# A backward trellis whose steps are counted from a copy: units one block later, fewer filler products

## The chip, the cores and the metric

The kernel runs on one core of a Trainium2 chip, as one launch. The metric is the device time of a run in microseconds (us), from its start to its end. The engines are PE (TensorE, with PEld for its weight loads), DVE (VectorE), ACT (ScalarE), POOL (GpSimd) and SP (SyncE). The kernel before took 1491.21 us, the median of 3 runs (1491.05 to 1492.65).

## The reference

```python
def _align_one(small, large):                 # small = ctx, 1024 x 512; large = layernorm(x), 1024 x 512
    D = _pairwise_euclidean(small, large)     # 1024 x 1024
    R = _dtw_cost(D)                          # r = d + min(up, left, diag), row by row
    i_idx, j_idx, valid = _backtrack(R, T_small, T_large)   # one path from (1023, 1023) to (0, 0)
    contrib = small[i_idx] * valid[:, None]
    return jnp.zeros((T_large, d)).at[j_idx].add(contrib)   # rows of ctx, summed along the path
...
x = x + vmap(_align_one)(ctx_1024, layernorm(x))            # batch of 4
xn = layernorm(x)                                           # then a gated feed-forward
xr = mu_r * xn + (1 - mu_r) * x_prev; xk = mu_k * xn + (1 - mu_k) * x_prev
return x + sigmoid(xr @ W_r.T) * (square(relu(xk @ W_k.T)) @ W_v.T)
```

The path through the 1024 by 1024 table is found backwards, step by step. For each row i of `small` the path covers a range of columns j, so the expansion is a product of a 0/1 matrix (row i marks its range of j) with the rows of ctx.

## The kernel before

**Forward and backward half.** The 128 partitions are 4 batches times 32 segments of 32 columns (`SEG, W`). A skewed sweep runs over `NT` = 1120 steps on DVE, four instructions a step, up to about 700 us. The backward half then runs the 1120 steps the other way, two DVE instructions a step: a scan (L1167) that writes row t - 1 of `ring` from row t and the stored choices, and a shuffle (L1171) that hands the edge to the next segment. The ring holds `RING` = 128 rows, two blocks of `TB` = 64 steps; blocks are numbered k = 17 down to 0 and i = 17 - k counts them in order of time. A row of the ring is non-zero where the path may still pass.

**Counting a block.** When DVE has finished a block (`bwd_block`), ACT writes the signs of its rows, one row further back, into `left`, which lies behind `ring` in the same region (L727, or L730 and L731). PE then adds up the 32 columns of both with 32 products by an fp16 identity (L963): a moving operand of 128 columns takes from each of 64 rows of the ring and of `left` one 16-bit value, 34 values (68 bytes) apart. Only then is the block's half of the ring free: PE raises `ring_free` (L967), and DVE waits for it at the 61st step of the next block (L1164 to 1166). ACT takes the sums out and rounds them in three instructions (L735, L740, L742), and SP writes them to `count_scratch` (L417).

**Stages and units.** Blocks 12, 8, 4 and 0 end a stage (`STAGE_BLOCK`). SP reads the counts of 256 rows back, skewed (L428); PE sums over segments (`row_counts`, L936, L937; L934 in the last stage); the result gives for each row the first and last column of its range (`path`, L748). A unit is 256 rows of one batch; there are 16, and the first 12 (`EARLY`) are worked in the backward half. For a unit ACT builds the 0/1 matrix in 2 times 3 steps of 1024 columns (`path_part`, L707, L709, L711), PE multiplies it with the high and low part of ctx, 8 outputs of 4 products each (`early_expand`, L951), ACT takes the outputs from PSUM into `estage` (`take_early`, L719), and POOL issues two DMAs that add the halves onto `acc` in SBUF (L524). While ACT takes the outputs of one unit it builds the matrix of the next; only the first of each stage is built by itself. The 4 last units come after the backward half (`expand`, L988), and then the feed-forward, which PE works through to the end.

**What sets the order.** Every engine has its own program, written out by hand. In block k ACT copies, waits for the count, rounds, and then works on a unit if `UNIT_AT` names one for the block: units 0 to 3 in blocks 12 to 9, units 4 to 7 in 8 to 5, units 8 to 11 in 4 to 1. So the unit of a stage block waits for the whole way of its counts through DRAM. PE runs filler products on `identw` (`busy`, L829) behind each unit (22) and around the row sums of each stage (18 and 14).

Of the kernel before, what the change touches and what calls it, by code (L numbers as in the profile page):

```python
# [6 lines left out]
FP16 = mybir.dt.float16  # L7
FP8 = mybir.dt.float8e5
FP8E4 = mybir.dt.float8e4
FP32R = mybir.dt.float32r  # L10
# [4 lines left out]
P = 128  # L15
# [16 lines left out]
INSIDE = 2.0**15  # L32
# [20 lines left out]
UC = 2  # L53
# [4 lines left out]
UNIT_AT = {STAGE_BLOCK[u // B] - u % B: u for u in range(EARLY)}  # L58
# [19 lines left out]
def dtw_ffn_kernel(nc, x, ctx_in, w_r, w_k, w_v, mu_r, mu_k, out):  # L78
    with ExitStack() as es:
# [63 lines left out]
        cmid = sb("cmid", [P, TB])  # L143
# [38 lines left out]
        both = part(reg_b, 22720, 2 * pitch, "p (q t w) -> p q t w", FP16, q=2, t=RING)  # L182
        left = both[:, 1]
# [63 lines left out]
        left_ready = sem("left_ready")  # L247
        ring_free = sem("ring_free")
# [72 lines left out]
        def _(sp):  # L321
# [88 lines left out]
            for k in reversed(range(NBLK)):  # L410
# [5 lines left out]
                sp.wait_ge(cnt_rounded, 2 * (i + 1))  # L416
                sp.dma_start(cnt_h[:, :, TB * k:TB * k + LEN[k]], cnt[:, k % 2, :, 0:LEN[k]])\  # L417
                  .then_inc(cnt_written[k % 2], 16)
                if k in STAGE_BLOCK:
# [5 lines left out]
                    for b in range(B):  # L425
                        src = bass.AP(cnt_scr.tensor, SEG * b * NT + SKEW * (SEG - 1) + P * STAGES[stage],
                                      [[NT - SKEW, SEG], [P * NT, 2], [1, P * UC]])
                        sp.dma_start(cun[SEG * b:SEG * b + SEG], src).then_inc(cun_loaded, 16)  # L428
# [6 lines left out]
        def _(pool):  # L435
# [53 lines left out]
            r = (NT - 1) % RING  # L489
# [60 lines left out]
        def _(act):  # L550
# [170 lines left out]
            for k in reversed(range(NBLK)):  # L721
# [4 lines left out]
                if k % 2:  # L726
                    act.activation(left[:, at:at + n, 1:W + 1], ring[:, at - 1:at - 1 + n, 1:W + 1], ACT.Sign)\  # L727
                       .then_inc(left_ready, 1)
                else:
                    act.activation(left[:, 0:1, 1:W + 1], ring[:, RING - 1:RING, 1:W + 1], ACT.Sign)  # L730
                    act.activation(left[:, 1:n, 1:W + 1], ring[:, 0:n - 1, 1:W + 1], ACT.Sign).then_inc(left_ready, 1)  # L731
                act.wait_ge(cnt_in_psum, i + 1)
                if i:
                    act.wait_ge(cnt_rounded, 2 * i)
                act.activation(cmid[:, 0:n], ps[k % 2][:, 0:n], ACT.Identity, bias=magic[:, 0:1], scale=1.0 / INSIDE)\  # L735
                   .then_inc(cnt_taken, 1)
# [555 lines left out]
```

## Time and profile before

| | |
|---|---|
| median of 3 runs | 1491.21 us |
| the profiled execution | 1489.5 us |
| its span, first to last instruction | 1487.8 us |
| DVE busy | 1273.2 us (86%) |
| PE busy | 1085.4 us (73%) |
| ACT busy | 598.6 us (40%) |
| POOL busy | 181.9 us (12%) |
| mean granted clock of TensorE | 0.806 |

The times in rows are microseconds from the span's start, and durations in the page's part 5 are nanoseconds. DVE's share is the mean of a first part in which it hardly rests and a last part in which PE sets the pace. Waits are read from the timelines, where `[7.51 <-PE ps L963]` means that the engine stood idle for 7.51 us until PE's instruction of line 963 released it. A granted clock of 0.50 is TensorE at 1.2 GHz, 1.00 is 2.4 GHz.

### The profile page before, as it was taken

Reading aid. Unit: us, or ns where it says so; the run is one execution under the profiler, and the core shown is the slowest. Engines: PE = TensorE matmul, PEld = TensorE weight load, DVE = VectorE, ACT = ScalarE, POOL = GpSimd, SP = SyncE. Lnnn points to the kernel's source line nnn. Section 1 sums busy time; section 2 is a strip of 40 time slices with the busy share of each in tenths; the row PEclk is TensorE's granted clock in tenths of the full one; section 3 lists DMA queues with packets and bytes.
Section 4 is the critical chain, followed back from the end, with each engine's and each line's share of the span. In section 5 each row is a group of like instructions: output and inputs, shape, how many; then the busy total and the mean of one; then the engine's idle time right before and its main releaser. Section 6 shows DMA issues by size and latency. Waiting matters only on the chain.

```text
span 1487.8 us, 21239 instructions
## 1 busy us (share of the span) xinstructions
PE 1085.4 (73%) x4573; PEld 705.7 (47%) x4590; DVE 1273.2 (86%) x9613; ACT 598.6 (40%) x926; POOL 181.9 (12%) x191
## 2 busy tenths in 40 slices
PE   6879999846634434430223799899899899999998
PEld 4663343312211113330112456455465688888887
DVE  6689999999999999999999979779582688687673
ACT  4334544334233332210011455544562355555553
POOL 4000000000000000000000011001001234443342
PEclk9888999987867666565555778878878999999999
DMA  8337654546569887463201177477467001010001
GB/s 304 41 44 131 149 131 93 114 72 122 77 159 219 233 226 158 72 179 114 77 20 32 39 178 165 98 175 177 91 149 163 1 29 58 29 58 29 22 22 43
DMA packets 199105, 159.67 MB, mean 107 GB/s; under 512 B 149152, under 2 KB 154272, under 8 KB 195904
## 3 DMA queue, kind: packets, MB, share of 16 engines
q1 hardware_dynamic: 171728, 73.61, 24.0%
q0 software_dynamic: 8048, 42.49, 12.4%
q10 hardware_dynamic: 19200, 42.21, 8.5%
q14 instruction: 92, 0.75, 0.2%
q8 instruction: 37, 0.61, 0.2%
HBM read 80.84 MB, written 52.28 MB: 89 GB/s over the span
## 4 chain that ended last, share of the span: by engine, by line
DVE 51%; PE 33%; ACT 10%; issue 4%; DMA 1%; SPq 0%; POOL 0%; ACTq 0%; POOLq 0%; DVEq 0%
DVE rrow L1130 18%; PE ps L1006 16%; DVE rrow L1126 10%; PE ps L963 6%; DVE reg_b L1134 4%; DVE reg_b L1138 4%; DVE reg_b L1167 4%; DVE mrow L1123 4%; PE ps L951 4%; DVE reg_b L1171 3%; PE ps L988 2%; ACT slot L711 2%; ACT work L707 2%; ACT work L709 2%; PE ps L829 1%
## 5 line engine op out<-in xcount | busy, mean ns | idle before, releaser
L1167 DVE TENSOR_TENSOR_SCAN reg_b<-reg_b 128x33 fp8e4<-128x33 bf16 x1120 | 324.8, 290 | 55.8 <-PEq L967 53.7
L1130 DVE TENSOR_TENSOR_SCAN rrow<-mrow,rrow,reg_b 128x33 f32<-128x33 f32 x1120 | 320.2, 286 | 0.0
L872 PE MATMUL ps<-reg_a,reg_b 128*128 128x512 f32 x448 | 214.2, 622 | 17.1 <-ACT reg_b L613 16.3
L963 PE MATMUL ps<-reg_b,identb 128*128 128x128 f16 (+1 forms) x576 | 129.8, 399 | 130.9 <-ACT reg_b L727 82.8
L1123 DVE TENSOR_TENSOR mrow<-rrow 128x32 f32<-128x32 f32 x1120 | 216.1, 193 | 0.6
L1171 DVE STREAM_SHUFFLE reg_b<-reg_b 128x1 bf16<-128x1 bf16 x1120 | 169.6, 151 | 0.1
L1126 DVE STREAM_SHUFFLE rrow<-rrow 128x1 f32<-128x1 f32 x1120 | 169.4, 151 | 0.2 <-issue 0.2
L963 PEld LDWEIGHTS ps<-reg_b,identb 128*128 128x128 f16 x576 | 67.8, 120 | 192.0 <-issue 51.1
L872 PEld LDWEIGHTS ps<-reg_a,reg_b 128*128 128x128 f32 x448 | 83.8, 197 | 113.8 <-issue 97.9
L626 ACT ACTIVATE reg_b<-reg_b,magic 128x2048 bf16<-128x2048 f16 (+1 forms) x18 | 35.2, 1958 | 216.1 <-DVEq L1122 201.3
L951 PE MATMUL ps<-slot 128*128 128x512 f32 x384 | 112.3, 460 | 12.3 <-ACT slot L711 9.6
L1138 DVE TENSOR_TENSOR reg_b<-mrow,rrow 128x64 fp8e5<-128x64 f32 x560 | 113.3, 202 | 0.0
L1134 DVE TENSOR_TENSOR reg_b<-rrow 128x64 fp8e5<-128x64 f32 x560 | 113.1, 202 | 0.0
L829 PE MATMUL ps<-iota,identw 128*128 128x512 bf16 x421 | 105.3, 409 | 8.5 <-POOL eps L456 5.4
L951 PEld LDWEIGHTS ps<-slot 128*128 128x128 f32 x384 | 86.9, 230 | 38.6 <-ACT slot L711 11.1
L1232 DVE TENSOR_SCALAR etmp<-reg_b,omu 128x256 f32<-128x256 f32 x128 | 40.2, 376 | 64.1 <-ACT reg_b L773 61.5
L505 POOL DMA_DIRECT2D slot<-part_scratch x16 | 15.7, 982 | 626.9 <-DVEq L1141 626.9
L835 PE MATMUL ps<-ident,reg_b 128*128 128x128 f32 x240 | 41.0, 327 | 63.8 <-DMA reg_b<-in_ctx 37.9
L904 PE MATMUL ps<-halves,minus 128*128 128x512 f32 x32 | 30.9, 967 | 70.1 <-ACT halves L671 70.1
L1006 PE MATMUL ps<-xk_high,w_high_part 128*128 128x256 f32 x256 | 73.9, 288 | 3.0 <-POOL xk_low L532 3.0
L829 PEld LDWEIGHTS ps<-iota,identw 128*128 128x128 bf16 x438 | 44.2, 105 | 66.4 <-issue 21.0
L1006 PE MATMUL ps<-xk_low,w_high_part 128*128 128x256 f32 x256 | 73.7, 288 | 0.0
(158 smaller groups left out, 2155.7 us busy)
## 6 DMA issues: line engine op xcount, KB each, us to landing
reg_b<-in_ctx SPq DMA_DIRECT2D x16, 1024.0 KB, 8.8
d_scratch<-reg_b ACTq DMA_DIRECT2D x64, 256.0 KB, 4.7
part_scratch<-halves ACTq DMA_DIRECT2D x32, 512.0 KB, 5.8
slot<-part_scratch POOLq DMA_DIRECT2D x16, 1024.0 KB, 10.0
reg_b<-d_scratch SPq DMA_DIRECT2D x56, 256.0 KB, 7.6
reg_a<-etmp POOLq DMA_DIRECT2D x12, 1024.0 KB, 7.1
reg_a<-reg_b POOLq DMA_DIRECT2D x12, 1024.0 KB, 8.0
choice_scratch<-reg_b ACTq DMA_DIRECT2D x16, 528.0 KB, 5.5
```

Of the source, the lines that this page charges most:

```text
L829: pe.matmul(ps[bank][:, :], identw[:, :], filler, start=True, stop=True)
L872: pe.matmul(ps[q % 4][:, :], ctxT[n % 2][:, k, P * b:P * b + P], xnT[:, k, N * b + C * h:N * b + C * h + C], start=(k == 0), stop=False)
L951: last = pe.matmul(dst, pm[u % 2][:, i, P * m:P * m + P], parts[u % 2][:, i, h], start=(i == 0 and h == 0), stop=(i == UC - 1 and h == 1))
L963: last = pe.matmul(ps[k % 2][:, 0:2 * n].rearrange("p (q t) -> p q t", q=2), identb[:, :], both[:, :, at:at + n, 1 + j], start=(j == 0), s ...
L1006: last = pe.matmul(dst, a[i][at_a(c)], b[j][at_b(c)], start=((i, j, c) == terms[0]), stop=((i, j, c) == terms[-1]))
L1123: dve.tensor_tensor(mrow[:, r, 0:W], rrow[:, (r - 1) % RR, 1:W + 1], rrow[:, (r - 1) % RR, 0:W], ALU.min).then_inc(dve_step, 1)
L1126: dve.stream_shuffle(rrow[:, (r + 2) % RR, 0:1], rrow[:, (r - 1) % RR, W + 1:W + 2], list(range(1, SEG)) + [0]).then_inc(dve_step, 1)
L1130: dve.tensor_tensor_scan(rrow[:, r, 1:W + 2], mrow[:, r, :], dring[:, k % 2, t % TB, :], rrow[:, r, 0:1], ALU.min, ALU.add).then_inc(dve_s ...
L1134: dve.tensor_tensor(pair_down(raw_up, t - 2), pair(rrow, r - 3, 1, W + 1), pair(rrow, r - 3, 0, W), ALU.is_lt, saturate=False).then_inc(dv ...
L1138: dve.tensor_tensor(pair_down(raw_leaves, t - 3), pair(mrow, r - 3, 0, W), pair(rrow, r - 3, 0, W), ALU.is_le, saturate=False).then_inc(dv ...
L1167: dve.tensor_tensor_scan(ring_out[:, (t - 1) % RING, 1:W + 2], choice[:, t % RING, :], ring[:, t % RING, 1:W + 2], ring[:, t % RING, 0:1], ...
L1171: dve.stream_shuffle(ring[:, (t - 2) % RING, 0:1], ring[:, t % RING, W + 1:W + 2], [SEG - 1] + list(range(SEG - 1))).then_inc(dve_step, 1)
```

## The change

The scan now writes row t of the ring from row t + 1. ACT copies the bytes of a finished block into `hist`, as they lie, 32 values a row without a gap and in one of two halves (8-bit in, fp16 out). PE counts from `hist` alone: one product that adds the pair (0, 36) to each row (`beside`) and 32 products whose moving operand takes each of the 64 values twice, the two columns side by side (a broadcast of 2 as the innermost dimension). ACT takes out both columns in one instruction, divided by 120 (`INSIDE`), and rounds both in another; the added 36 lets the second column round to the other of the two counts. DVE waits at the first step of a block for the copy (not the count) of the block two earlier. A unit runs one block later, behind the block's count; of the third stage, units 8 and 9 both run in block 3. In a stage block ACT and PE now finish the unit of the stage before, and then take the row sums and build the next matrix. The fillers behind units and around the first three row sums are gone; those around the last stand behind the loop. `mid` waits for the added units of its own batch, and `mid_norm(0)` for all.

```diff
-UNIT_AT = {STAGE_BLOCK[u // B] - u % B: u for u in range(EARLY)}
+UNITS_AT = {}
+for _u in range(EARLY):
+    UNITS_AT.setdefault(STAGE_BLOCK[_u // B] - max(_u % B + 1 - _u // (EARLY - B), 1), []).append(_u)
...
-        both = part(reg_b, 22720, 2 * pitch, "p (q t w) -> p q t w", FP16, q=2, t=RING)
-        left = both[:, 1]
+        ring_bytes = part(reg_b, 22720, pitch, "p (t w z) -> p t w z", U8, t=RING, w=W + 2)[:, :, :, 1]
+        hist = part(reg_b, 22720 + pitch, W * TB, "p (a t w) -> p a t w", FP16, a=2, w=W)
+        beside = part(reg_b, 22720 + pitch + W * TB, TB, "p (t q) -> p t q", FP16, q=2)
...
-                if k % 2:
-                    act.activation(left[:, at:at + n, 1:W + 1], ring[:, at - 1:at - 1 + n, 1:W + 1], ACT.Sign)\
-                       .then_inc(left_ready, 1)
-                else:
-                    act.activation(left[:, 0:1, 1:W + 1], ring[:, RING - 1:RING, 1:W + 1], ACT.Sign)
-                    act.activation(left[:, 1:n, 1:W + 1], ring[:, 0:n - 1, 1:W + 1], ACT.Sign).then_inc(left_ready, 1)
+                act.activation(hist[:, k % 2, 0:n], ring_bytes[:, at:at + n, 1:W + 1], ACT.Copy).then_inc(hist_ready, 1)
                 act.wait_ge(cnt_in_psum, i + 1)
...
-                act.activation(cnt[:, k % 2, 1, 0:n], ps[k % 2][:, n:2 * n], ACT.Copy).then_inc(cnt_rounded, 1)
                 act.wait_ge(cnt_taken, i + 1)
-                act.activation(cnt[:, k % 2, 0, 0:n], cmid[:, 0:n], ACT.Identity, bias=magic[:, 1:2])\
-                   .then_inc(cnt_rounded, 1)
-                if k in UNIT_AT:
-                    u = UNIT_AT[k]
-                    if u % B == 0:
-                        act.wait_ge(path_in_psum, 1 + u // B)
-                        after(act.activation(path[:, :, :, :], ps[4][:, 0:2 * UC * B]
...
+                act.activation(cnt[:, k % 2, :, 0:n], cmid[:, :, 0:n], ACT.Identity, bias=magic[:, 1:2])\
+                    .then_inc(cnt_rounded, 1)
+                for u in UNITS_AT.get(k, ()):
                     if u % B < B - 1 and u:
                         act.wait_ge(early_in_psum, JT * u)
...
+                if k in STAGE_BLOCK[:-1]:
+                    stage = STAGE_BLOCK.index(k)
+                    act.wait_ge(path_in_psum, 1 + stage)
+                    after(act.activation(path[:, :, :, :], ps[4][:, 0:2 * UC * B]
...
-                for j in range(W):
-                    last = pe.matmul(ps[k % 2][:, 0:2 * n].rearrange("p (q t) -> p q t", q=2), identb[:, :],
-                                     both[:, :, at:at + n, 1 + j], start=(j == 0), stop=(j == W - 1))
+                sums = ps[k % 2][:, 0:2 * n].rearrange("p (t q) -> p t q", q=2)
+                pe.matmul(sums, identb[:, :], beside[:, 0:n], start=True, stop=False)
+                for j in range(W):
+                    last = pe.matmul(sums, identb[:, :], hist[:, k % 2, 0:n, j].unsqueeze(2).broadcast_to([P, n, 2]),
+                                     start=False, stop=(j == W - 1))
                 last.then_inc(cnt_in_psum, 1)
-                pe.wait_ge(cnt_in_psum, i + 1)
-                pe.sem_inc(ring_free, 1)
-                if k in STAGE_BLOCK:
-                    busy(18, 5)
+                for u in UNITS_AT.get(k, ()):
+                    early_expand(u)
+                if k in STAGE_BLOCK[:-1]:
                     row_counts(STAGE_BLOCK.index(k))
-                    busy(14, 5)
-                if k in UNIT_AT:
-                    early_expand(UNIT_AT[k])
-                    busy(22, 5)
+            busy(18, 5)
+            row_counts(len(STAGES) - 1)
+            busy(14, 5)
...
-                if t % TB == 3 and k < NBLK - 1:
-
-                    dve.wait_ge(ring_free, NBLK - 1 - k)
-                dve.tensor_tensor_scan(ring_out[:, (t - 1) % RING, 1:W + 2], choice[:, t % RING, :],
-                                       ring[:, t % RING, 1:W + 2], ring[:, t % RING, 0:1],
+                if t % TB == TB - 1 and k < NBLK - 2:
+
+                    dve.wait_ge(hist_ready, NBLK - 2 - k)
+                dve.tensor_tensor_scan(ring_out[:, t % RING, 1:W + 2], choice[:, t % RING, :],
+                                       ring[:, (t + 1) % RING, 1:W + 2], ring[:, (t + 1) % RING, 0:1],
                                        ALU.max, ALU.mult).then_inc(dve_step, 1)
...
             def mid(g):
-                if g == 0:
+                if g % GB == 0:
                     for h in range(2):
-                        dve.wait_ge(early_added[h], 16 * EARLY)
+                        dve.wait_ge(early_added[h], 16 * (EARLY - B + g // GB + 1))
```

On ACT, at the border of stages 0 and 1, the kernel before has this order: unit 3 behind the count of block 9 (the eight L719), then block 8 with its copy (L730, L731), its count, and at once the wait for the row sums (L748).

```order
L719 ACTIVATE etmp<-ps 128x512 [waits early_in_psum,early_added0]
L719 ACTIVATE etmp<-ps 128x512 [waits early_in_psum] x3
L719 ACTIVATE reg_b<-ps 128x512 [waits early_in_psum,early_added1]
L719 ACTIVATE reg_b<-ps 128x512 [waits early_in_psum] x3
L730 ACTIVATE reg_b<-reg_b 128x32 [waits cnt_in_psum,bwd_block]
L731 ACTIVATE reg_b<-reg_b 128x63x32
L735 ACTIVATE cmid<-ps,magic 128x64 [waits cnt_rounded,cnt_in_psum]
L740 ACTIVATE cnt<-ps 128x64 [waits cnt_written0]
L742 ACTIVATE cnt<-cmid,magic 128x64 [waits cnt_taken]
L748 ACTIVATE path<-ps 128x16 [waits path_in_psum]
```

The changed kernel has there, from the copy of block 8 on:

```order
L734 ACTIVATE reg_b<-reg_b 128x2048 [waits cnt_in_psum,bwd_block]
L738 ACTIVATE cmid<-ps,magic 128x128 [waits cnt_rounded,cnt_in_psum]
L744 ACTIVATE cnt<-cmid,magic 128x128 [waits cnt_taken,cnt_written0]
L727 ACTIVATE etmp<-ps 128x512 [waits early_in_psum,early_added0]
L727 ACTIVATE etmp<-ps 128x512 [waits early_in_psum] x3
L727 ACTIVATE reg_b<-ps 128x512 [waits early_in_psum,early_added1]
L727 ACTIVATE reg_b<-ps 128x512 [waits early_in_psum] x3
L756 ACTIVATE path<-ps 128x16 [waits path_in_psum]
```

The eight outputs of the unit moved from ahead of the copy to between the count and the row sums, whose DMAs run beside them.

On PE at the same place the kernel before has, behind the last products of unit 3, 22 fillers, the count of block 8, 18 fillers, the row sums (L936, L937) and 14 fillers.

```order
L951 MATMUL ps<-slot 128x512 x3
L829 MATMUL ps<-iota,identw 128x512 x22
L963 MATMUL ps<-reg_b,identb 128x128 [waits cnt_rounded,left_ready]
L963 MATMUL ps<-reg_b,identb 128x128 x31
L829 MATMUL ps<-iota,identw 128x512 [waits cnt_in_psum]
L829 MATMUL ps<-iota,identw 128x512 x17
L936 MATMUL ps<-nbsel,reg_b 128x4 [waits dist_step,cun_loaded]
```

The changed kernel counts block 8 first (L965 is the product with `beside`), then expands unit 3 (L953, of which the first and last rows stand here), and goes to the row sums (L938).

```order
L965 MATMUL ps<-reg_b,identb 128x128 [waits cnt_rounded,hist_ready]
L967 MATMUL ps<-reg_b,identb 128x128 x32
L953 MATMUL ps<-slot 128x512 [waits early_taken,parts_loaded1,pm_ready]
L953 MATMUL ps<-slot 128x512 x3
...
L953 MATMUL ps<-slot 128x512 [waits early_taken]
L953 MATMUL ps<-slot 128x512 x3
L938 MATMUL ps<-nbsel,reg_b 128x4 [waits dist_step,cun_loaded]
```

The fillers are gone, and the row sums stand behind a whole expansion.

In block 3 ACT of the changed kernel goes from the last outputs of unit 8 straight to those of unit 9, and only then to the copy of block 2 (L734). Its rows, without those in the middle of unit 9:

```order
L727 ACTIVATE reg_b<-ps 128x512 [waits early_in_psum,pm_ready]
L727 ACTIVATE reg_b<-ps 128x512 [waits early_in_psum]
L727 ACTIVATE etmp<-ps 128x512 [waits early_in_psum,early_added0]
L715 ACTIVATE work<-iota,path 128x1024
L727 ACTIVATE etmp<-ps 128x512 [waits early_in_psum,dist_step]
...
L727 ACTIVATE reg_b<-ps 128x512 [waits early_in_psum]
L734 ACTIVATE reg_b<-reg_b 128x2048 [waits cnt_in_psum,bwd_block]
```

Before, a copy and a count stood between any two units.

## Rows read from the trace of the kernel before

**Rows 1.** Page, part 5: the backward scan (busy, mean ns, idle before it, releaser).

```profile
L1167 DVE TENSOR_TENSOR_SCAN reg_b<-reg_b 128x33 fp8e4<-128x33 bf16 x1120 | 324.8, 290 | 55.8 <-PEq L967 53.7
```

**Rows 2.** Waits of 790 to 1360 us: us in total, times, longest.

```profile
ACT cmid L735 <- PE ps L963: 111.2, 14, 9.5
...
DVE reg_b L1167 <- PEq L967: 53.7, 9, 17.8
...
DVE path L1181 <- PE ps L934: 26.7, 1, 26.7
```

**Rows 3.** Timeline of ACT, blocks 11 to 9: start, us, [idle before <-releaser].

```profile
860.08 1.91 ACT L727 ACTIVATE reg_b<-reg_b 128x2048 f16<-128x2048 bf16 x1
869.50 0.31 ACT L735 ACTIVATE cmid<-ps,magic 128x64 f32<-128x64 f32 x1 [7.51 <-PE ps L963]
...
869.84 0.35 ACT L742 ACTIVATE cnt<-cmid,magic 128x64 f32<-128x64 f32 x1
871.93 0.60 ACT L719 ACTIVATE etmp<-ps 128x512 f32<-128x512 f32 x1 [1.74 <-PE ps L951]
...
882.91 0.24 ACT L730 ACTIVATE reg_b<-reg_b 128x32 f16<-128x32 bf16 x1
...
905.84 1.91 ACT L727 ACTIVATE reg_b<-reg_b 128x2048 f16<-128x2048 bf16 x1
...
924.79 0.23 ACT L730 ACTIVATE reg_b<-reg_b 128x32 f16<-128x32 bf16 x1
```

**Rows 4.** Timeline of ACT, then of PE, in block 8 (stage 1).

```profile
936.66 0.35 ACT L742 ACTIVATE cnt<-cmid,magic 128x64 f32<-128x64 f32 x1
945.36 0.18 ACT L748 ACTIVATE path<-ps 128x16 f32<-128x16 f32 x1 [8.35 <-PE ps L937]
...
951.48 1.15 ACT L711 ACTIVATE slot<-work,one 128x1024 fp32r<-128x1024 f32 x1
...
943.37 0.39 PE L936 MATMUL ps<-nbsel,reg_b 128*128 128x4 f32 x2 [1.84 <-DMA reg_b<-count_scratch]
...
944.96 0.36 PE L937 MATMUL ps<-bsel,reg_b 128*128 128x4 f32 x2
```

**Rows 5.** Timeline of ACT, then of DVE, behind the last block.

```profile
1147.90 0.35 ACT L742 ACTIVATE cnt<-cmid,magic 128x64 f32<-128x64 f32 x1
...
1154.41 0.17 DVE L1181 COPY path<-ps 128x16 f32<-128x16 f32 x1 [26.73 <-PE ps L934]
```

**Rows 6.** Timeline of SP: choice loads, issued as a block of DVE ends.

```profile
821.96 0.33 SPq L404 DMA_DIRECT2D reg_b<-choice_scratch  x1
...
842.89 0.34 SPq L404 DMA_DIRECT2D reg_b<-choice_scratch  x1
```

**Rows 7.** Timeline of PE and its loads: counts of 64 and 128 columns, fillers.

```profile
718.34 3.78 PE L963 MATMUL ps<-reg_b,identb 128*128 128x64 f16 x32 [51.03 <-ACT reg_b L727]
...
718.30 3.54 PEld L963 LDWEIGHTS ps<-reg_b,identb 128*128 128x128 f16 x32 [51.14 <-issue]
...
740.13 7.41 PE L963 MATMUL ps<-reg_b,identb 128*128 128x128 f16 x32 [18.01 <-ACT reg_b L731]
...
924.32 4.70 PE L829 MATMUL ps<-iota,identw 128*128 128x512 bf16 x21
```

**Rows 8.** Windows around the count of block 11: us, busy, PEclk, DMA.

```profile
860.00:862.00 2.00, 0.72 (x4) 0.11 (x2) 2.00 (x19) 1.99 (x2) 1.22 (x2) 1.00 0.86 172
...
864.00:870.00 6.00, 5.70 (x26) 2.98 (x24) 0.34 (x4) 0.50 (x3) 0.00 (x0) 0.50 1.02 240
870.00:873.00 3.00, 3.00 (x8) 2.32 (x9) 2.90 (x28) 1.26 (x3) 0.00 (x0) 0.50 0.66 168
...
874.00:880.00 6.00, 5.93 (x27) 4.45 (x27) 6.00 (x56) 5.91 (x8) 0.87 (x1) 1.00 0.13 29
```

**Rows 9.** Timeline of POOL, and page part 6: the adding DMAs (us to landing).

```profile
878.08 0.87 POOL L524 DMA_DIRECT2D reg_a<-etmp  x1 [15.68 <-ACT etmp L719]
...
reg_a<-etmp POOLq DMA_DIRECT2D x12, 1024.0 KB, 7.1
```

More of the change, by code:

```diff
@@ L142, in dtw_ffn_kernel @@
         padm = sb("padm", [P, NT - N], BF16)
-        cmid = sb("cmid", [P, TB])
+        cmid = sb("cmid", [P, 2, TB])
         cnt = sb("cnt", [P, 2, 2, TB])
@@ L246, in dtw_ffn_kernel @@
         bwd_block = sem("bwd_block")
-        left_ready = sem("left_ready")
-        ring_free = sem("ring_free")
+        hist_ready = sem("hist_ready")
         cnt_in_psum = sem("cnt_in_psum")
@@ L425, in _ @@
                     for b in range(B):
-                        src = bass.AP(cnt_scr.tensor, SEG * b * NT + SKEW * (SEG - 1) + P * STAGES[stage],
-                                      [[NT - SKEW, SEG], [P * NT, 2], [1, P * UC]])
+                        src = bass.AP(cnt_scr.tensor, SEG * b * NT + SKEW * (SEG - 1) + P * STAGES[stage] + 1,
+                                      [[NT - SKEW, SEG], [P * NT - 1, 2], [1, P * UC]])
                         sp.dma_start(cun[SEG * b:SEG * b + SEG], src).then_inc(cun_loaded, 16)
@@ L488, in _ @@
             after(pool.memset(part(reg_b, 22720, 2 * pitch), 0.0))
-            r = (NT - 1) % RING
+            after(pool.memset(beside[:, :, 1], BESIDE))
+            r = NT % RING
             after(pool.memset(ring[:, r, 1:W + 2], GAIN))
@@ L725, in _ @@
                     act.wait_ge(cnt_in_psum, i - 1)
[L726 to L731 removed]
+                act.activation(hist[:, k % 2, 0:n], ring_bytes[:, at:at + n, 1:W + 1], ACT.Copy).then_inc(hist_ready, 1)
                 act.wait_ge(cnt_in_psum, i + 1)
                 if i:
[L734 to L736 removed]
+                    act.wait_ge(cnt_rounded, i)
+                act.activation(cmid[:, :, 0:n], ps[k % 2][:, 0:2 * n].rearrange("p (t q) -> p q t", q=2), ACT.Identity,
+                               bias=magic[:, 0:1], scale=1.0 / INSIDE).then_inc(cnt_taken, 1)
                 if i >= 2:
                     act.wait_ge(cnt_written[k % 2], 16 * (i // 2))
[L740 removed]
                 act.wait_ge(cnt_taken, i + 1)
[L742 to L753 removed]
+                act.activation(cnt[:, k % 2, :, 0:n], cmid[:, :, 0:n], ACT.Identity, bias=magic[:, 1:2])\
+                    .then_inc(cnt_rounded, 1)
+                for u in UNITS_AT.get(k, ()):
                     if u % B < B - 1 and u:
@@ L759, in _ @@
                             path_part(u + 1, m // 3, m % 3)
+                if k in STAGE_BLOCK[:-1]:
+                    stage = STAGE_BLOCK.index(k)
+                    act.wait_ge(path_in_psum, 1 + stage)
+                    after(act.activation(path[:, :, :, :], ps[4][:, 0:2 * UC * B]
+                                         .rearrange("p (q i b) -> p q i b", q=2, i=UC), ACT.Copy))
+                    if stage:
+                        act.wait_ge(early_in_psum, JT * (B * stage - 1))
+                    for step in range(3 * UC):
+                        path_part(B * stage, step // 3, step % 3)
             def deviation(g):
@@ L1210, in mid_norm @@
             def mid_norm(g):
+                if g == 0:
+                    for h in range(2):
+                        dve.wait_ge(early_added[h], 16 * EARLY)
                 if g:
```

18 lines of the change are left out of this document (7 added, 11 removed).

## Prediction

> **What bounds the kernel now.** I read the waits first, then the timelines of ACT, PE and SP in the backward half, then the clock in windows. The backward scan shows 324.8 us of work and 55.8 us of idle time, 53.7 of it released by PE's sequencer on L967, which raises `ring_free` [rows 1]. The list of waits has the same 53.7 us in nine waits, the longest 17.8 us [rows 2]. So DVE, whose steps look like the bound, is held up by the counting. Its own pace is 20.93 us a block, from one choice load to the next in a stretch where it didn't wait [rows 6].
>
> What holds the counting up is ACT, which itself waits 111.2 us for counts in 14 waits [rows 2], one a round. A round of ACT with a unit runs from copy to copy, 860.08 to 882.91, 22.83 us, and ACT never rests at its end [rows 3]. Its parts: the copy and the wait for the count, 9.42 us (7.51 of it idle); cmid to the end of cnt, 0.69 us; from there to the next copy, the unit, 12.72 us. A stage's last unit builds no matrix, and its round takes 18.95 us (905.84 to 924.79) [rows 3]. Both are to be held against 20.93. A stage block adds a wait of 8.35 us for the row sums and 7.3 us for the next matrix (945.36 to 952.63) [rows 4], in which nothing of a unit is done; that is where DVE's longest wait comes from. The last counts are ready at 1148.25 [rows 5]; DVE, done since 1127.7, takes the path at 1154.41 after 26.73 us of rest [rows 5]. From there the feed-forward follows, which the change leaves alone. So the question is: how much earlier than 1148.25 are the last counts ready?
>
> **The count.** Before, 32 products of 128 columns take 7.41 us, 232 ns each, and in the first, half block 32 products of 64 columns take 3.78 us, 118 ns each [rows 7]. Every column there is a separate 16-bit value, 68 bytes from the next, so a column costs about 1.8 ns. The fillers, 512 columns side by side, take 224 ns each, 0.44 ns a column [rows 7]. A column is thus dear because it stands alone. The changed products have 128 columns but only 64 addresses, each taken twice in a row. No row shows such a read. The bounds are 33 times 118 ns = 3.9 us, if an address read twice costs once, and 33 times 232 = 7.65 us, if every column costs a read; below the first the weight loads stand, 3.54 us for 32 [rows 7]. I take 3.9: two columns of one address are nearer to neighbours in a filler than to columns 68 bytes apart. The time did not follow the clock either, which fell from 1.00 to 0.50 within a count [rows 8], so the read is what it waits for.
>
> The Trainium skill (SBUF — State Buffer, Door 1: The DMA port swizzle) says that reads within one 16-byte line run at full bandwidth if at least two fall into it, and that each step to a new line pays. By that rule the sum has 3.9 us; without it, 7.65. The 232 ns at both clocks agree with its second half; no row here shows the first.
>
> **ACT's round.** The copy: 2048 values in one instruction as before, 1.91 us (in odd blocks two, 0.24 more, which go); other types may change that by some tenths, which I put at nothing, since copies of 16-bit values show the same size. cmid and cnt: two instructions of 128 columns instead of three of 64, about 0.75 instead of 0.69 us. The wait for the count falls by 3.52. So the copy to the end of cnt takes 6.65 us, a round with a matrix 22.83 - 3.52 + 0.06 = 19.37 us, and one without 15.49 us, both under 20.93. That is the turn: ACT stops being the bound in plain blocks, and DVE, whose new wait is for a copy 1.9 us long instead of a count, runs on at its own pace.
>
> In stage blocks 8 and 4 the unit (without a matrix) runs beside the DMAs of the row sums: counts to path took 8.35 us, the unit takes about as long. PE does the row sums after the expansion, 1.6 us for 8 pairs up to the start of the last [rows 4]; with the last product's end some 1.4 us come behind the unit. Then 7.3 us for the matrix: 15.49 + 1.4 + 7.3 = 24.2 us.
>
> **In order of time.** DVE ends block 12 at 821.96, and each block further takes 20.93 us unless it waits. ACT, start of the copies:
> - Block 12, no unit: 821.96 + 6.65 + 8.35 + 7.3, ready at 844.3. Block 11: 844.3. Block 10: 863.8 (DVE's end 863.8). Block 9: 884.75 (DVE). Block 8: 905.7 (DVE), and it holds ACT for 24.2.
> - Block 7: 929.9; 6: 949.3; 5: 968.7; ACT is behind by 3.3, 1.8 and 0.2 us. Block 4: 989.4 (DVE), for 24.2. Block 3: 1013.6.
> - Block 3 has two units. Unit 8 ends at 1033.0. Unit 9 needs no copy and no count, but its first output goes where unit 8's lie until POOL has added them: POOL issued 18.0 us after the copy before, so 14.5 now, at 1028.1; the DMA lands 7.1 us or more later [rows 9], about 1035.7. So ACT waits 2.7 us there, a new wait, and behind it stand ten outputs and steps and the copy of block 2. From the first take to the next copy 10.98 us (871.93 to 882.91): 1046.7.
> - DVE starts block 0 at 1052.2 and needs the copy of block 2, done at 1048.7: no wait, by 3.5 us. It ends at 1073.1. Block 2: 1046.7, block 1: 1066.0, block 0: 1081.5, counts ready at 1088.2.
>
> Against 1148.25 that is 60.0 us earlier, more than DVE's 53.7 of waits, since the 4.70 us of fillers that stood ahead of the count of each stage block [rows 7] go too. What is late next is ACT in the last three blocks: DVE ends some 8 us before the last copy.
>
> **What costs nothing, and its cover.** The 33rd product is in the 3.9. POOL's loads of parts and adding DMAs keep their order; unit 11's are added about 1089 (1081.5 and 7.1), before the path itself is there, at 1094. SP's queue: a count's DMA stands ahead of the next choice load, which is issued at a block's end and has a block, 20.93 us, to land. Behind DVE's new wait stand its own 128 instructions of a block only. The last fillers stand as before, and cover the counts' way through DRAM, 6 us to DVE's copy [rows 5].
>
> So the profiled execution: 1489.5 - 60.0 = 1429.5 us. The median of the runs shown is 1.7 us above it; I predict 1431.
>
> **The rivals.**
> - *Every column costs a read.* The count stays at 7.65 us. Rounds of 23.1 us, above DVE's 20.93; stage blocks 27.95; the chain is ACT's from block 12 on: 848.0, 917.3 (block 8), 945.3, 1014.6 (block 4), 1042.5, with two units 1079.1 (block 2), 1102.2, 1121.5, counts at 1131.9. Gain 16.4: 1475. For it: in all rows a column that stands alone costs 1.8 ns. Against it: none of them reads the same address twice.
> - *PE stays cold in expansions.* The clock falls to 0.50 in a count though PE is busy 5.70 of 6.00 us, expansions begin at 0.50, and it is 1.00 from 874 [rows 8]. If it doesn't rise without the fillers, 32 products of 512 columns take about 32 times 0.45 = 14.3 us (twice a filler's 0.224, an estimate from [rows 7]), longer than ACT needs. Rounds are 6.65 + 14.3 + 0.9 = 21.85, with or without a matrix, stage blocks 30.5, unit 9 14.3: counts at 1122.9, gain 25.4, 1466. Against it: in these rows the rise follows the expansion's own products, and the warmth of the fillers was lost within the count.
> The Trainium skill (TensorE: Matmul & The Clock Gate, Part 1: The HAM clock gate) has the slow clock as the default, which only sustained work lifts; that speaks against taking the fillers out, and by it this rival has its time. The trace agrees with the rise behind work, not with busy as the measure, since it fell while PE counted.
> - *Slower: the new layout reads worse.* Rows in `hist` are 64 bytes apart where they were 68. If such a pitch brings reads together on one part of the memory, a column costs more than before. From a count of 8.9 us (7.65 + 16.4/13, 270 ns a product) the kernel is slower; at twice the price, 15.3 us, 13 blocks with 7.65 more each bring 1475 + 99 = 1574. No row shows such a pitch for PE; against it, the rows hold nothing that would set 64 bytes apart from 68.
>
> **How the numbers follow.** The forecast 0.67, cold expansions 0.10, every column a read 0.17, slower 0.06. About 0.2%, 3 us, is what a measurement of this kernel can tell from no change. All cases but the last are faster by far more; for a count near 8.9 us I leave 0.02. Faster 0.92, same 0.02, slower 0.06. The forecast's own range is 1423 to 1442 (a copy or a landing some tenths or us off, in the last three blocks without cover). To leave out no more than 2 in 10 the range must reach the case at 1475: 1423 to 1477.
>
> **What the next profile would show.** Right: the 33 products in about 3.9 us; no idle time before the scan but small ones; ACT idle about 4 us before cmid; a wait for the adding DMA at unit 9's first output; DVE's path wait at about 20 us or more, since its end comes earlier still; the feed-forward of the same length. Wrong: a count of 7.6 us, which alone takes away three quarters of the gain; PEclk at 0.50 through the expansions; DVE waiting for `hist_ready` in the third stage; choice loads landing late.

## The result, and the profile after

The changed kernel takes 1445.94 us (median of 4 runs, 1444.84 to 1448.99), the kernel before 1491.13 beside it: a ratio of 0.9698, 95% interval [0.9681, 0.9715]. The forecast was 1431, its own range 1423 to 1442, the wide range 1423 to 1477. So the sign and the wide range held, and 15 us of the 60 foretold did not come.

The profiled execution took 1445.05 us with a span of 1443.3, so the span fell by 44.5 us. First its page, the row of the backward scan (part 5), which answers to [rows 1].

```profile
L1169 DVE TENSOR_TENSOR_SCAN reg_b<-reg_b 128x33 fp8e4<-128x33 bf16 x1120 | 324.8, 290 | 12.2 <-ACT reg_b L734 10.1
```

The work is the same 324.8 us; of the 55.8 us of idle time 12.2 are left. The list of waits between 790 and 1130 us (total, times, longest) says where ACT and DVE stand now, against [rows 2].

```profile
ACT cmid L738 <- PE ps L967: 54.4, 14, 3.9
...
ACT reg_b L734 <- DVEq L1165: 35.4, 5, 14.3
ACT path L756 <- PE ps L939: 35.4, 3, 14.8
...
DVE path L1183 <- PE ps L936: 27.7, 1, 27.7
...
DVE reg_b L1169 <- ACT reg_b L734: 10.1, 1, 10.1
```

ACT's waits for counts are halved (111.2 to 54.4 us). Of its five waits for DVE two lie ahead of the first unit, where ACT of before waited too (11.0 and 10.7 us); the other three, 1.49 to 2.88 us at the copies of blocks 10 to 8, are new, and there DVE sets the pace. But the wait for the row sums, L756, has grown to 14.8 us at its longest, where block 8 of before had 8.35 [rows 4], and DVE rests as long as before ahead of the last path.

The timeline of PE shows the count of block 11, which answers to [rows 7].

```profile
844.18 0.29 PE L965 MATMUL ps<-reg_b,identb 128*128 128x128 f16 x1 [9.30 <-ACT reg_b L734]
844.26 3.71 PE L967 MATMUL ps<-reg_b,identb 128*128 128x128 f16 x32
847.73 6.60 PE L953 MATMUL ps<-slot 128*128 128x512 f32 x28
```

From the first of the 32 products to the first of the expansion 3.47 us pass, 108 ns each, where before 128 columns took 232. The timeline of ACT in blocks 11 and 10 answers to [rows 3].

```profile
842.21 1.91 ACT L734 ACTIVATE reg_b<-reg_b 128x2048 f16<-128x2048 uint8 x1
848.01 0.37 ACT L738 ACTIVATE cmid<-ps,magic 128x128 f32<-128x128 f32 x1 [3.89 <-PE ps L967]
848.47 0.40 ACT L744 ACTIVATE cnt<-cmid,magic 128x128 f32<-128x128 f32 x1
848.92 0.60 ACT L727 ACTIVATE etmp<-ps 128x512 f32<-128x512 f32 x1
...
861.51 1.91 ACT L734 ACTIVATE reg_b<-reg_b 128x2048 f16<-128x2048 uint8 x1 [1.49 <-DVEq L1165]
```

Copy to the end of cnt takes 6.66 us (6.65 foretold). The first take stands right behind cnt; before it waited 1.74 us [rows 3]. The next copy waits 1.49 us for DVE. So plain rounds are what was foretold, or better. The stage block isn't: the same view from block 8 on.

```profile
903.55 1.91 ACT L734 ACTIVATE reg_b<-reg_b 128x2048 f16<-128x2048 uint8 x1 [2.88 <-DVEq L1165]
...
909.81 0.40 ACT L744 ACTIVATE cnt<-cmid,magic 128x128 f32<-128x128 f32 x1
...
929.31 0.18 ACT L756 ACTIVATE path<-ps 128x16 f32<-128x16 f32 x1 [12.04 <-PE ps L939]
...
936.61 1.91 ACT L734 ACTIVATE reg_b<-reg_b 128x2048 f16<-128x2048 uint8 x1
...
954.91 1.91 ACT L734 ACTIVATE reg_b<-reg_b 128x2048 f16<-128x2048 uint8 x1
```

Block 8 holds ACT for 33.06 us (24.2 foretold): from the end of cnt at 910.21 to path 19.1 us pass, 12.04 of them idle behind the unit. The plain round behind it takes 18.30. The chain of work that ended last shows what those 19.1 us are (start, us, piece).

```profile
910.24 3.98 DMA count_scratch<-cnt
914.27 0.32 SPq L435
914.63 1.62 SPq L435
916.30 1.22 SPq L435
917.56 8.09 DMA reg_b<-count_scratch
925.70 0.59 PE ps L938 x2
...
997.45 6.89 DMA count_scratch<-cnt
...
1097.74 6.11 DMA count_scratch<-cnt
```

In block 8 the write takes 4 us, the issue of the four loads up to the start of the last 3.3, the last load 8.1, and the row sums up to path 3.7. The chain of before in block 8 is shorter:

```profile
937.03 2.96 DMA count_scratch<-cnt
...
941.34 1.98 DMA reg_b<-count_scratch
```

There these four pieces take 3.0, 1.3, 2.0 and 2.0 us. So of the 10.7 us that the way has grown, 9.1 lie in the DMAs and 1.6 in the row sums.

What else is under way is in POOL's timeline after: a load of parts issued 8.5 us ahead of the counts' write, the two adding DMAs 4 and 7.5 us behind its start, a further load of parts. Each moves 1 MB.

```profile
901.74 1.06 POOL L513 DMA_DIRECT2D slot<-part_scratch  x1
914.18 0.86 POOL L532 DMA_DIRECT2D reg_a<-etmp  x1 [11.38 <-ACT etmp L727]
917.79 0.85 POOL L532 DMA_DIRECT2D reg_a<-reg_b  x1 [2.76 <-issue]
918.34 1.06 POOL L513 DMA_DIRECT2D slot<-part_scratch  x1
```

Before, the last unit's adds had been issued 15.2 and 11.6 us ahead of the write, which began at 937.03. They landed 7.1 and 9.5 us after their issue, ahead of it.

```profile
921.80 0.86 POOL L524 DMA_DIRECT2D reg_a<-etmp  x1 [13.72 <-ACT etmp L719]
925.42 0.85 POOL L524 DMA_DIRECT2D reg_a<-reg_b  x1 [2.76 <-issue]
```

That POOL's DMAs are the cause is so far only a guess, which the experiments test.

### The profile page after: what moved, and what is told of

Same layout as the page of the kernel before. It is cut to its first block, busy times and chain, and to the rows that moved or that the text cites. A ratio compares the mean times of both kernels' runs of the same rounds, so it can differ in the third digit from the quotient of the medians.

```text
span 1443.3 us, 20526 instructions
## 1 busy us (share of the span) xinstructions
PE 920.2 (64%) x4246; PEld 648.9 (45%) x4248; DVE 1272.8 (88%) x9613; ACT 599.6 (42%) x899; POOL 182.0 (13%) x192
## 4 chain that ended last, share of the span: by engine, by line
DVE 58%; PE 26%; ACT 8%; DMA 4%; issue 3%; SPq 1%; POOL 0%; ACTq 0%; POOLq 0%; DVEq 0%
DVE rrow L1132 19%; PE ps L1008 17%; DVE rrow L1128 11%; DVE reg_b L1169 8%; DVE reg_b L1173 6%; DVE reg_b L1136 5%; DVE reg_b L1140 5%; DVE mrow L1125 4%; PE ps L967 2%; PE ps L990 2%; DMA reg_b<-count_scratch 1%; ACT work L717 1%; ACT slot L719 1%; DMA count_scratch<-cnt 1%; ACT reg_b L734 1%
## 5 line engine op out<-in xcount | busy, mean ns | idle before, releaser
L1169 DVE TENSOR_TENSOR_SCAN reg_b<-reg_b 128x33 fp8e4<-128x33 bf16 x1120 | 324.8, 290 | 12.2 <-ACT reg_b L734 10.1
L965 PE MATMUL ps<-reg_b,identb 128*128 128x128 f16 (+1 forms) x18 | 5.0, 280 | 225.8 <-ACT reg_b L734 225.8
L965 PEld LDWEIGHTS ps<-reg_b,identb 128*128 128x128 f16 x18 | 1.9, 104 | 231.3 <-ACT reg_b L734 180.2
L953 PE MATMUL ps<-slot 128*128 128x512 f32 x384 | 97.3, 407 | 7.2 <-ACT etmp L727 4.0
L953 PEld LDWEIGHTS ps<-slot 128*128 128x128 f32 x384 | 72.9, 196 | 27.3 <-ACT etmp L727 9.4
L1008 PE MATMUL ps<-xk_high,w_low_part 128*128 128x256 f32 x256 | 73.2, 286 | 0.0
L734 ACT ACTIVATE reg_b<-reg_b 128x2048 f16<-128x2048 uint8 (+1 forms) x18 | 33.5, 1862 | 94.1 <-DVEq L1165 94.0
## 6 DMA issues: line engine op xcount, KB each, us to landing
slot<-part_scratch POOLq DMA_DIRECT2D x16, 1024.0 KB, 11.5
```

Of the source, the lines that this page charges most:

```text
L734: act.activation(hist[:, k % 2, 0:n], ring_bytes[:, at:at + n, 1:W + 1], ACT.Copy).then_inc(hist_ready, 1)
L953: last = pe.matmul(dst, pm[u % 2][:, i, P * m:P * m + P], parts[u % 2][:, i, h], start=(i == 0 and h == 0), stop=(i == UC - 1 and h == 1))
L1008: last = pe.matmul(dst, a[i][at_a(c)], b[j][at_b(c)], start=((i, j, c) == terms[0]), stop=((i, j, c) == terms[-1]))
L1169: dve.tensor_tensor_scan(ring_out[:, t % RING, 1:W + 2], choice[:, t % RING, :], ring[:, (t + 1) % RING, 1:W + 2], ring[:, (t + 1) % RING, ...
```

## The experiments

Each was timed in three rounds beside the kernel before. The median of before was 1491.16 us beside the first four, 1492.43 beside the next four and 1491.26 beside the last.

**Is the short count due to the shared address?** The two columns of a count lie 64 apart in PSUM and in the order of reading, instead of side by side. Nothing else differs; the address of a value is still read twice, but 64 reads later.

```diff
-  hist[:, k % 2, 0:n, j].unsqueeze(2).broadcast_to([P, n, 2])
+  hist[:, k % 2, 0:n, j].unsqueeze(1).broadcast_to([P, 2, n])
```

> The changed kernel, but with the two columns of a value 64 columns apart in the count (column order q, t and not t, q): the same 64 addresses of hist, each still read twice, never twice in a row. Theory 1 (the count got short because an address read twice in a row costs one read): the 33 products take 33 times 232 ns = 7.65 us and not the 3.5 us that they take now, ACT's round goes from 18.3 to about 22.4 us, above DVE's 20.9, and the run from 1446 to 1470 to 1485 us. Rival (the copy without gaps, or the fewer different addresses, made it short, whatever the order): 3.5 us and 1446 us. Rival (the gain is DVE's freed wait alone): the count is longer but the run stays within 5 us of 1446.

Measured: 1461.3 us (1459.86 to 1463.37), ratio 0.9802 [0.9787, 0.9816]. The timeline of PE in block 11:

```profile
848.71 7.12 PE L967 MATMUL ps<-reg_b,identb 128*128 128x128 f16 x32
```

7.12 instead of 3.71 us, so it is the adjacency that makes the count short; the layout of 64 bytes and the copying alone leave a product at 222 ns. A pair then costs at most what a column that stands alone did (64 of them took 118 ns [rows 7], 64 pairs take 108). Whether the pair's read would allow less is not shown: the weight loads keep PEld busy for 3.51 us of the 32 products, about 0.11 us each. The clock doesn't set the 108 ns: in the last count of the kernel with fillers put back (below) the granted clock is 1.00, and the 32 products take 3.70 us.

A round with a matrix takes 21.99 us. The time came out faster than foretold (1470 to 1485), because the long way of the counts is absent here: ACT's timeline has path in block 8 9.90 us behind the end of cnt and in block 4 9.27, right behind the unit.

```profile
932.61 0.18 ACT L756 ACTIVATE path<-ps 128x16 f32<-128x16 f32 x1 [1.08 <-PE ps L939]
```

In this slower kernel the last unit's first adding DMA is issued at 928.43, behind the issue of the four loads (924.44 to 926.17). So two things differ from the changed kernel, the longer count and the missing collision.

**Do POOL's DMAs lengthen the counts' way?** Where a stage ends, POOL holds the load of parts and the two adds that it issues for the stage's last unit until the counts that SP reads back there have been loaded. For the last stage it holds the adds alone.

```diff
+  if u % B == B - 1 and u < EARLY - 1:
+      pool.wait_ge(cun_loaded, 16 * B * (u // B + 2))
   if u >= 1:
       load_parts(u + 1)
+  if u == EARLY - 1:
+      pool.wait_ge(cun_loaded, 16 * B * len(STAGES))
```

> The changed kernel, but POOL holds back the adding DMAs of units 3 and 7 and the loads of parts around them until the counts of the stage have come back from DRAM (a wait on cun_loaded), and the adds of unit 11 and the load behind them too. Theory 1 (the counts' way through DRAM got longer because it now runs beside these transfers of 1 MB): from the end of cnt to the path 8 to 9 us in blocks 8 and 4 and not 19.1 and 22.6, to the last path about 6 and not 11; the last counts ready 9 us earlier, the run 1428 to 1434 us. Rival (row sums wait for the expansion ahead of them on a PE at the lower clock, or the new skewed addresses are slow): the way stays within 3 us of what it is, and the run within 4 us of 1446.

Measured: 1428.46 us (1423.94 to 1433.04), ratio 0.9581 [0.9556, 0.9605], the fastest version of this study. ACT's timeline in block 8, and DVE's behind the last block:

```profile
905.18 1.91 ACT L738 ACTIVATE reg_b<-reg_b 128x2048 f16<-128x2048 uint8 x1 [2.32 <-DVEq L1169]
...
911.44 0.40 ACT L748 ACTIVATE cnt<-cmid,magic 128x128 f32<-128x128 f32 x1
...
920.78 0.18 ACT L760 ACTIVATE path<-ps 128x16 f32<-128x16 f32 x1 [1.08 <-PE ps L943]
...
928.08 1.91 ACT L738 ACTIVATE reg_b<-reg_b 128x2048 f16<-128x2048 uint8 x1
```

```profile
1089.96 0.17 DVE L1187 COPY path<-ps 128x16 f32<-128x16 f32 x1 [16.90 <-PE ps L940]
```

Counts to path fell from 19.1 to 8.9 us, the stage block to 22.90 (24.2 foretold), and behind the last count (its end at 1083.82) the path comes after 6.1 us instead of 11.5. So 17.5 us are what the collision with POOL's DMAs costs the run.

Which of POOL's transfers? In the next kernel only the adds wait, and the load of parts goes out as early as after the change.

```diff
   if u >= 1:
       load_parts(u + 1)
+  if u % B == B - 1:
+      pool.wait_ge(cun_loaded, 16 * B * (u // B + 2))
```

> The changed kernel with POOL holding only the adding DMAs of units 3, 7 and 11 behind the loads of the counts; the load of the next parts, which was held too in the run with 1428.5 us, goes out as early as in the changed kernel. Theory 1 (the adding DMAs do the harm: two of 1 MB, issued some 4 and 7 us behind the counts): 1426 to 1432, ACT idle before path about 1 us in both stage blocks. Theory 2 (the parts load, which takes 13 us there, does half of it): 1434 to 1441, ACT idle 4 to 8 us before path.

Measured: 1431.17 us (1429.26 to 1433.26), ratio 0.959 [0.9569, 0.9612]. ACT waits 3.89 us for path in block 8 and 1.54 in block 4 (about 1 in both was expected).

```profile
923.33 0.18 ACT L758 ACTIVATE path<-ps 128x16 f32<-128x16 f32 x1 [3.89 <-PE ps L941]
```

So most of the harm is the adds'. In block 8 the two kinds of transfer act on different pieces. With the adds alone held, SP still issues the first load 4.5 us behind the counts' write (911.93 to 916.43), much as after the change, and 1.7 us behind it where the load of parts is held too (911.87 to 913.57). The loads themselves are short in both, 2.4 and 2.0 us at the median. In the run's time the load of parts may add up to 3 us, but the runs of the two versions overlap.

**Did the fillers matter?** First the kernel before without those behind units and around the first three row sums.

```diff
-  busy(18, 5)
+  if not k:
+      busy(18, 5)
   row_counts(STAGE_BLOCK.index(k))
...
   early_expand(UNIT_AT[k])
-  busy(22, 5)
```

> The kernel before without its filler products in the backward half (those around the last row sums stay). Theory 1 (fillers only cost where they stand ahead of the count of a stage block, 2.0 us three times, and warm nothing but the row sums, which take 3.4 us cold and 1.6 warm): 1486 to 1492 us. Rival (fillers were a main cost): 4.7 us in each of 13 places, down to 1470 us or less. Rival (fillers keep the expansions at the higher clock): expansions of about 14 us, 1500 us or more.

Measured: 1493.24 us (1490.44 to 1494.42, 10 runs), ratio 1.0012 [1.0002, 1.0022], a little above the first theory's range. In block 8 2.0 us are won from copy to the end of cnt (12.22 to 10.19) and 2.5 lost from there to path (8.35 to 10.80), most of it in the row sums, as PE's timeline shows:

```profile
944.11 0.59 PE L936 MATMUL ps<-nbsel,reg_b 128*128 128x4 f32 x2 [7.92 <-DMA reg_b<-count_scratch]
944.56 0.57 PE L937 MATMUL ps<-nbsel,reg_b 128*128 128x4 f32 x2
944.99 0.57 PE L936 MATMUL ps<-nbsel,reg_b 128*128 128x4 f32 x2
```

The pairs follow each other by 0.43 us; with fillers ahead 8 of them took 1.6 us to the start of the last [rows 4]. Then the changed kernel with the fillers put back:

```diff
   early_expand(u)
+  busy(22, 5)
...
+  busy(18, 5)
   row_counts(STAGE_BLOCK.index(k))
+  busy(14, 5)
```

> The changed kernel with the fillers of before put back: 22 behind each unit, 18 ahead of and 14 behind each row sum. Theory 1 (the clock comes up with the dense count, the fillers warm nothing that is cold, and they lie mostly in PE's idle time of a round, 18.3 us less 3.5 of count and 8.4 of expansion): the time stays or grows a little, since behind unit 8 they stand ahead of unit 9's products and behind units 3 and 7 ahead of the row sums: 1446 to 1452. Theory 2 (the fillers carried warmth that the changed kernel misses, in the row sums at 0.43 instead of 0.22 us a product and in the first takes): two stage blocks of 1.8 us and some tenths a round are won, 1438 to 1443.

Measured: 1445.39 us (1444.37 to 1446.54), ratio 0.9686 [0.9666, 0.9705], no change, and just between the two expectations: the row sums are 0.22 us apart again and counts to path falls from 19.1 to 17.3 us in block 8 and from 22.6 to 19.8 in block 4. It is lost again in block 3 (32.87 us against 31.39) and in the last count, ahead of which fillers stand (8.73 us from copy to the end of cnt against 6.62), so that nothing of it reaches the end.

**Does DVE's wait for the copy matter?**

```diff
-  dve.wait_ge(hist_ready, NBLK - 2 - k)
+  dve.wait_ge(cnt_in_psum, NBLK - 2 - k)
```

> The changed kernel in which DVE, at the first step of a block, waits for the count of the block two earlier instead of for its copy; nothing else differs. The count ends 3.7 us behind the copy. Theory 1 (ACT's chain of copies sets the end, and DVE is ahead of it by more than that in nearly all blocks): DVE's one wait of 10.1 us grows to about 13.8, one or two small ones come, and the run stays within 1445 to 1450. Theory 2 (waiting for the copy is itself a large part of the gain): every block pays up to 3.7 us, 1460 or more.

Measured: 1444.22 us (1440.75 to 1449.04), ratio 0.968 [0.9647, 0.9714]. In the list of waits DVE's wait is now

```profile
DVE reg_b L1169 <- PE ps L967: 13.1, 2, 10.8
```

It grew by 3.0 us in total and cost nothing: ACT doesn't need that block yet. With so short a count, releasing the ring by the copy instead of the count is worth nothing here.

**What is the units' move worth?** The changed kernel with the blocks and the order of before for units; once as it is, once with the last unit's adds held as above, and once with the columns of a count 64 apart.

```diff
-  UNITS_AT.setdefault(STAGE_BLOCK[_u // B] - max(_u % B + 1 - _u // (EARLY - B), 1), []).append(_u)
+  UNITS_AT.setdefault(STAGE_BLOCK[_u // B] - _u % B, []).append(_u)
...
-  for u in UNITS_AT.get(k, ()):
-      early_expand(u)
   if k in STAGE_BLOCK[:-1]:
       row_counts(STAGE_BLOCK.index(k))
+  for u in UNITS_AT.get(k, ()):
+      early_expand(u)
```

> The changed kernel, but with the units in the blocks where they were before, each stage's first unit behind the row sums of its own block (path, matrix, then the expansion). Theory 1 (what the later units save in waiting they lose again where their transfers meet the counts): stage blocks hold ACT 35 us, the other rounds of a stage 18.3, 18.3 and 14.6, a stage 86 us and so near DVE's 83.7; counts to path 8.6 us in every stage; the last counts ready at about 1085 and the run at 1430 to 1437 us, faster than the changed kernel. Rival (units one block later are a main part of the gain): 10 us more in each of three stages, 1460 us or more.

> Units in the blocks and the order of before, with the shared address in the count, and in addition POOL holds the adding DMAs of a stage's last unit until the next stage's counts have been loaded. From the rounds measured so far: block 12 819.6 + 35.3 (6.7 count, 8.6 counts to path, 7.3 matrix, 12.7 unit), then 18.3, 18.3 and a round without matrix of 13.6, so block 8 starts when DVE is done (905), block 4 at 990.6 likewise, and from there 92.2 us to the last counts: 1082.8, as with the new order and held adds (1083.8). Theory 1 (moving the units one block on gains nothing by itself, the gain is the count, and what it lost is the collision): 1425 to 1433. Theory 2 (the move gains once the collision is gone, since the unit lies beside the counts' way through DRAM): 1436 to 1446, well behind the 1428.5 of the new order with held adds.

> The two columns of a count 64 apart (every column a read again, as in the run with 1461.3 us), and the units in the blocks and the order of before (as in the run with 1446.8 us). Theory 1 (moving the units one block on pays where ACT sets the pace, since a unit then fills the wait for the counts; with the short count DVE sets the pace and it pays nothing): from the rounds measured, 22.0 with a matrix, 17.2 without, and in a stage block 10.1 to the end of cnt, 8.6 to path, 7.3 matrix, 12.7 unit, together 38.7, so 99.9 a stage; from block 12 at 820.7 the last counts come at 820.7 + 3 times 99.9 + 10.1 = 1130.5, against 1118.9 with the units one block on: 11.6 later, 1470 to 1483 with up to some us of collision a stage. Theory 2 (moving the units pays nothing here either): 1458 to 1465.

Measured, medians in us:

| | units as before | units one block on |
|---|---|---|
| every column a read | 1484.45 (0.9948 [0.9931, 0.9964]) | 1461.3 |
| shared address | 1446.79 (0.9701 [0.9685, 0.9718]) | 1445.94 |
| shared address, adds held | 1431.37 (0.9588 [0.9567, 0.9609]) | 1428.46; adds alone 1431.17 |

The first expectation failed: I took the gain to be in the count alone and the old order to be free of the collision. It isn't, since the last unit's round is shorter now too. ACT's timeline in block 8 of the kernel with the old order (second row):

```profile
908.64 1.90 ACT L734 ACTIVATE reg_b<-reg_b 128x2048 f16<-128x2048 uint8 x1
914.89 0.40 ACT L744 ACTIVATE cnt<-cmid,magic 128x128 f32<-128x128 f32 x1
930.70 0.18 ACT L749 ACTIVATE path<-ps 128x16 f32<-128x16 f32 x1 [15.40 <-PE ps L939]
951.17 1.91 ACT L734 ACTIVATE reg_b<-reg_b 128x2048 f16<-128x2048 uint8 x1
```

The block holds ACT 42.5 us, and its wait for path is 15.40. Held, it is 8.68 us and the time 15.4 us shorter. The second held (1425 to 1433). The third was right in kind, and the time came out 1.5 us above its range: with a long count the move is worth 23 us, since ACT sets the pace and every microsecond of a unit beside the counts' way counts. ACT's timeline in block 8 of that kernel:

```profile
945.32 0.18 ACT L749 ACTIVATE path<-ps 128x16 f32<-128x16 f32 x1 [11.20 <-PE ps L939]
```

Here 8.6 us to path were reckoned; with 11.55 in block 4 that makes 5.6 of the 12.3 us by which the last counts came later than reckoned (1142.77 against 1130.5). Another 2.0 are the later start of block 12, and the rest is spread over the rounds. With the short count the move is worth 3 us at most, and where both versions hold the adds alone, nothing (1431.37 and 1431.17). In the new order with held transfers ACT ends three of four rounds of a stage in a wait for DVE (2.32 us in the row above), so most of what the move saves there is spent resting; and from the copy of block 4 to the end of the last cnt ACT takes 94.5 us in the new order with held transfers and 92.1 in the old.

## Why the prediction was right, and where it was not

**The bound.** That the counting held DVE up, through ACT, is borne out: with 3.4 us more a count (columns apart) 15.4 us of the run go again. Since the collision is absent there, the fair comparison is with the version that holds POOL's DMAs, and against it 32.8 us go.

**The count** was to take 33 times 118 ns = 3.9 us; it took 3.8 with the first product. The choice between the bounds 3.9 and 7.65 was right, and the columns-apart kernel shows the upper one (7.12). By the Trainium skill (SBUF — State Buffer, Door 1: The DMA port swizzle) it could be read: two consecutive accesses to one 16-byte line run at full bandwidth. The trace now agrees with that half too, as far as the weight loads let it be seen (108 ns), for two reads of one address; two different values of one line were not tried. The rival at 1475 is the columns-apart kernel, and was 13.7 us too slow for it; the rival by a slower pitch falls, since that kernel reads rows 64 bytes apart at 222 ns a product.

**A round** with a matrix was to take 19.37 us and took 18.30. The 1.07 us are the first take's wait, which was 1.74 us [rows 3] and is 0.67 in this round (none in block 11).

```profile
943.93 0.60 ACT L727 ACTIVATE etmp<-ps 128x512 f32<-128x512 f32 x1 [0.67 <-PE ps L953]
```

It fell because the clock now rises at the end of the count or about 1 us into the expansion. Windows of the changed kernel around the counts of blocks 11 and 10 (engines' busy time, PEclk, DMA):

```profile
844.00:848.00 4.00, 3.82 (x34) 3.83 (x35) 4.00 (x39) 0.12 (x1) 0.00 (x0) 0.54 0.02 4
848.00:852.00 4.00, 4.00 (x19) 3.29 (x19) 4.00 (x38) 3.81 (x6) 0.00 (x0) 1.00 0.07 16
864.00:868.00 4.00, 4.00 (x32) 3.84 (x31) 4.00 (x39) 0.60 (x2) 0.00 (x0) 0.50 1.15 231
868.00:872.00 4.00, 4.00 (x18) 3.26 (x17) 4.00 (x39) 3.29 (x5) 0.00 (x0) 0.98 0.93 338
```

At the granted clock of 0.50 (1.2 GHz) PE starts the count, and nearly all of the expansion behind it has 1.00 (2.4 GHz). Before, the clock fell from 1.00 to 0.50 early in a count in which PE was then busy 5.70 of 6.00 us, and the first 3 us of the expansion had 0.50 [rows 8]. So the rival of cold expansions was wrong in its premise: no filler is needed for the rise.

**The step that failed: "counts to path took 8.35 us, the unit takes about as long", and with it "what costs nothing", the counts' 6 us through DRAM at the end.** The mechanism stands (the unit lies beside the counts' way), but 8.35 us came from a block in which the last unit's adds had been issued 15.2 and 11.6 us ahead of the counts' write. One block on, the load of parts is issued shortly ahead of that way and the unit's own adds within it (behind the last block 9.9 and 6.3 us ahead of it), and it takes 19.1 and 22.6 us, and 11.5 at the end. I followed POOL's DMAs for their order and for what waits for them, and not for what they run beside. The Trainium skill (DMA: Bandwidth & Descriptors, Issuing engines are not separate DMA queues) states that DMAs of all issuing engines run on the same 16 engines and interleave; the trace agrees (64 KB written in 3.98 to 6.89 us here, and 1.7 us from the write to the loads' issue where the adds and the load of parts are held).

**The sum,** by the times of the last counts' end: 1097.67 against 1088.2. Block 12 began 2.3 us earlier than reckoned; block 8 cost 8.9 more (33.06 against 24.2), block 4 12.3 more (36.50); the rounds between gave back 5.4 (4.0 by being shorter than 19.37 us, 1.4 since ACT no longer had to wait for DVE), and those of the last stage 4.2. These make 9.4. The 9.6 us given back were not foretold; they hide nearly half of what the two stage blocks cost. The way through DRAM at the end took 5.3 more, the rest of the kernel 0.8. Together 15.5 us, the difference between 60.0 and 44.5.

**Smaller steps.** Unit 9's wait for the adding DMA was foretold as 2.7 us and is 2.22:

```profile
1047.37 0.60 ACT L727 ACTIVATE etmp<-ps 128x512 f32<-128x512 f32 x1 [2.22 <-DMA reg_a<-etmp]
```

DVE was to wait nowhere, by 3.5 us at block 0; it waits there for 10.1 us, since block 4 made ACT 12.3 us late. The fillers ahead of a stage's count were reckoned as part of the gain, by their 4.70 us; they held the count up by 2.0 us (12.22 against 10.19 from copy to the end of cnt, before with and without them). And the row sums, put at 1.6 us up to the start of the last, take 3.15 now (925.70 to 928.85): PE does them at a granted clock of 0.50, as a window of block 8 shows.

```profile
926.00:930.00 4.00, 3.27 (x16) 3.19 (x15) 4.00 (x39) 0.66 (x2) 0.00 (x0) 0.50 0.93 314
```

The two about cancel, which both experiments on fillers show. Two copies a block stood in the even blocks and not in the odd ones as reckoned, and cost 0.1 us (10.21 against 10.11 from copy to the end of cnt) and not 0.24. That the path at the end waits over 20 us came true, for 27.7 us, but for another reason than the one given: not DVE's earlier end, but the counts' late one.

**What stays open.** Why in block 8 the adds lengthen the loads of the counts (8.09 us for the last) and the load of parts their write is not shown, nor whether a pair of columns would cost less than 108 ns a product without the weight loads. In the fastest version DVE still waits 16.9 us for the path, now for ACT's four units in the last stage.

## What to carry to other kernels

When a step is moved into the shadow of a wait, look at what the wait consists of: if it is a small DMA, list every transfer that the moved step issues within it or shortly ahead of it, and hold those that nobody waits for until the small one has landed. What two edits bring together is not the sum of what each brings: the move was worth 23 us alone and 3 or none beside the short count. A price read in a quiet block holds in quiet blocks only.

## What the runs showed of the hardware

- Two neighbouring columns of a moving operand that read one address cost PE no more than one column that stands alone: 128 columns in 108 ns, against 222 where the same addresses come 64 columns apart and 232 where they are all different. At granted clocks of 0.50 and 1.00 the 32 products took the same, 3.71 and 3.70 us.
- The granted clock fell from 1.00 to 0.50 early in a count of separate columns and stayed there, with PE busy 5.70 us of 6.00 [rows 8]; it rose from 0.50 to 1.00 at the end of a count of pairs in block 11, 3.82 us busy of 4.00, and about 1 us behind the count's end in block 10.
- A 64 KB write to DRAM with POOL's transfers of 1 MB under way took 3.98, 6.89 and 6.11 us in the changed kernel, and 1.65 behind the last block of before. SP's issue of the four loads took 4.51 us in block 8 instead of 1.73, and the last load 8.09 instead of 1.98.
